# Rotary attention, plain float32 scores: the PV matmuls of a pair's first head in five portions from step 9 instead of four from step 10

## The chip, the cores and the metric

The program runs on one core of a Trainium2 chip. The metric is device time in microseconds (us), the median of several executions; the kernel before was timed in three. One further execution was profiled, and the rows below are from that one.

## The reference, cut to what matters

The kernel computes a two-layer sequence block with residuals in float32. The change touches only its first part, an attention of 16 heads of width 64 over 2 batches of 1024 tokens:

```python
q, k, v = to_heads(xn @ w_qkv)                      # 2 x 16 x 1024 x 64
q, k = rope(q), rope(k)                             # all tokens but the first
dots = einsum('bhqd,bhkd->bhqk', q, k) * 64**-0.5   # 1024 x 1024 for each head
attn = softmax(dots)
out = einsum('bhqk,bhkd->bhqd', attn, v)            # "PV" below
x = x + out @ w_out
```

Routed experts, a block-wise masked attention and a channel mix follow. They are the same instructions in both kernels.

## The kernel before, in words

Heads are worked through in pairs: 8 pairs for each of 2 batches, 16 in all. A pair has a first head "a" and a second head "b". The names in the trace and in the order end in that letter: `k_halvesa`, `q_twicea`, `probs_Ta`, `v_repa`, `wo_cura`.

A pair takes 16 steps (`slot` in the code, `SLOTS = 16`), one for each tile of 128 query rows: steps 0 to 7 for head a, 8 to 15 for head b. The step number inside its half is `r = s % 8`. Every engine runs its own list of these steps, written out by hand, and they meet in semaphores. In step s:

- TensorE (PE) makes the scores of tile s + 1 (`scores`, two matmuls at L434), into one of two PSUM buffers in turn. It first waits until the exponentials of tile s - 1, which sit in that buffer, are taken.
- VectorE (DVE) takes the row maximum of tile s + 1 (`row_max`, L641), then turns the exponentials of tile s in 32 x 32 blocks into `probs_T` (`turn_blocks`, L647).
- ScalarE (ACT) takes the exponentials of tile s + 1 with that maximum as bias (`exponentials`, L556).

Other work is placed in fixed steps. The PV matmuls of a finished head (`values`, L446) need all 8 turned tiles of that head, so they stand in the other half: head b of the pair before in steps 2 to 5, head a of this pair in steps 10 to 13 (`PV_SLOTS = (2, 3, 4, 5)` in terms of r). A head has 16 key steps, each of 8 matmuls of 32 rows by 64 columns that go to four row groups; a portion is 4 key steps, 32 matmuls. All of them add up in the four banks of `acc`. Ahead of its first portion PE waits for four things: the turned tiles (`probs_turned`), the values (`v_loaded`), the banks free of the last group's projection (`out_kept`, counted by ACT's `keep_projected`, L568) and free of the last projected item (`item_kept`). After the last portion ACT copies `acc` to `attn_T` (`keep_attention`, L562), and in r = 6 and 7 PE multiplies by the output weights (`project_out`, L454) while ACT scales the result (`keep_projected`). The projections of q, k and v for a later pair ("items", L421 and L426) use two of the same banks, in steps 14, 15, 0, 6 and 7. The item of step 14 waits for the first half of `keep_attention`.

The steps are rolled into a hardware loop from step 10 (`LOOP_FROM`) to step 9 of the next pair, 15 times. Steps 0 to 9 of the first pair stand ahead of the loop, steps 10 to 15 of the last behind it, and then a tail with head b's last PV. So the backward branch of each engine (L216) stands between step 9 and step 10.

Of the kernel before, what the change touches and what calls it, by code (L numbers as in the profile page):

```python
# [139 lines left out]
def rotary_attention(nc, core, x, affine, rope, w_qkv, w_out, sw, sb_, w1, sort, slots_x, v_rows):  # L140
# [5 lines left out]
    with ExitStack() as st:  # L146
# [4 lines left out]
        KB, KB_HALF = N // 32, N // 64  # L151
# [48 lines left out]
        PLACED, V_PARTS, ITEMS = 64, 64, 6  # L200
        ITEM_SLOTS = {14: (2, (0,)), 15: (2, (1,)), 0: (1, (2, 3)), 6: (1, (4,)), 7: (1, (5,))}
        FIRST_ITEM_SLOTS = {0: (1, (0,)), 1: (1, (1,)), 2: (1, (2,)), 3: (1, (3,)), 6: (1, (4,)), 7: (1, (5,))}
        PV_SLOTS = (2, 3, 4, 5)
        OUT_SLOTS = (6, 7)
        LOOP_FROM = 10

        def count(p, per_pair, c):

            it, k = p
            return k * per_pair + c if it is None else it * per_pair + (k * per_pair + c)  # L210
# [19 lines left out]
        def items_at(s, first, last, tail):  # L230

            return (0, ()) if tail or last else (FIRST_ITEM_SLOTS if first else ITEM_SLOTS).get(s, (0, ()))

        def group_before(s, first, tail):

            return not (first and s < TB) and not (tail and s >= TB)

        with nc.Block() as block:
# [180 lines left out]
            def _(pe):  # L419
                def project_T(i, half, to, xn=xn_cur):  # L420
                    nc.tensor.matmul(to, w_cur[:, i, :], xn[:, half * 512:half * 512 + 512],  # L421
                                     start=True, stop=True).then_inc(item_ready, 1)
# [7 lines left out]
                def scores(s):  # L430
                    h, tile = s // TB, s % TB
                    for half in range(2):
                        rows = slice(64 * half, 64 * half + 64)
                        last = nc.tensor.matmul(score_ps[s % 2][:, half * 512:half * 512 + 512], q_twice[h][rows, tile * P:tile * P + P],  # L434
                                                k_halves[h][rows, :], start=True, stop=True)
                    last.then_inc(scores_ready, 1)

                def values(h, steps, done):

                    for i in steps:  # L440
                        for c in range(2):
                            block_ = i + KB_HALF * c
                            v_block = block_ % 4 * TB + block_ // 4
                            for a in range(4):
                                rows = slice(32 * a, 32 * a + 32)
                                ins = nc.tensor.matmul(acc_ps[64 * c:64 * c + 64, a, 0:TB * 32], v_rep[h][rows, v_block, :], probs_T[h][rows, block_, :],  # L446
                                                       start=i == 0, stop=i == KB_HALF - 1)
                    if done:
                        ins.then_inc(pv_done, 1)
# [8 lines left out]
                def slot(p, s, first=False, last=False, tail=False):  # L458
                    h, r = s // TB, s % TB
                    if not tail and not (last and s == SLOTS - 1):  # L460
                        if not (first and s == 0):
                            pe.wait_ge(probs_ready, count(p, SLOTS, s))
                        if s == TB - 1:
                            pe.wait_ge(operands_placed[1], count(p, PLACED, PLACED))
                        if s == SLOTS - 1:
                            pe.wait_ge(operands_placed[0], count(p, PLACED, 2 * PLACED))
                        scores((s + 1) % SLOTS)
                    if r in PV_SLOTS and group_before(s, first, tail):
                        if r == PV_SLOTS[0]:
                            pe.wait_ge(probs_turned, count(p, SLOTS, TB * h))  # L470
                            pe.wait_ge(v_loaded[1 - h], count(p, V_PARTS, V_PARTS * h))
                            pe.wait_ge(out_kept, count(p, 4, 2 * h))
                            pe.wait_ge(item_kept, ITEMS * (PAIRS + 1) if tail else count(p, ITEMS, (ITEMS + 4, 2 * ITEMS)[h]))
                        chunk = KB_HALF // len(PV_SLOTS)
                        k = PV_SLOTS.index(r)
                        values(1 - h, range(k * chunk, k * chunk + chunk), r == PV_SLOTS[-1])
                        if tail and r == PV_SLOTS[-1]:
                            pe.wait_ge(probs_ready, SLOTS * PAIRS)
                            turn_next(0)
                    ahead, items = items_at(s, first, last, tail)  # L480
                    for j in items:
                        if first:
                            pe.wait_ge(item_kept, ITEMS + max(j - 1, 0))
                        elif j in (2, 3):
                            pe.wait_ge(item_kept, count(p, ITEMS, ITEMS + j - 1))
                        elif j in (0, 1):
                            pe.wait_ge(attn_kept, count(p, 4, 1))
                        else:
                            pe.wait_ge(attn_kept, count(p, 4, -1))
                        if j == 0:  # L490
                            pe.wait_ge(w_loaded, count(p, 16, 16 * ahead + 16))
                            pe.wait_ge(xn_loaded, count(p, 16, 16 * ahead))
                        to = acc_ps[:, 2 + j % 2, :]
                        if j < 4:
                            project_T(j // 2, j % 2, to)
                        else:
                            project_v(j - 4, to)
                    if r in OUT_SLOTS and group_before(s, first, tail):
                        pe.wait_ge(attn_kept, count(p, 4, 2 * h))
                        pe.wait_ge(wo_loaded[1 - h], count(p, 32, 32 * h))  # L500
                        project_out(1 - h, OUT_SLOTS.index(r))
# [10 lines left out]
                def turn_next(b):  # L512
                    for q in (2 * b, 2 * b + 1):
                        pe.wait_ge(xn_ready, 4 + q + 1)
                        for t in range(4):
                            ins = nc.tensor.transpose(score_ps[b][:, q % 2 * 512 + t * P:q % 2 * 512 + t * P + P], next_xn[:, 4 * q + t, :], core.ident[:])
                        ins.then_inc(xnT_ready, 1)
# [28 lines left out]
            def _(act):  # L546
# [8 lines left out]
                def exponentials(s):  # L555
                    nc.scalar.activation(probs[s % 2][:], score_ps[s % 2][:], ACT.Exp, bias=negmax[:, s:s + 1],  # L556
                                         accum_out=den[:, s:s + 1]).then_inc(probs_ready, 1)
# [13 lines left out]
                def slot(p, s, first=False, last=False, tail=False):  # L571
                    h, r = s // TB, s % TB
                    if not tail and not (last and s == SLOTS - 1):
                        act.wait_ge(negmax_ready, count(p, SLOTS, s + 2))
                        if not (first and s == 0):
                            act.wait_ge(probs_turned, count(p, SLOTS, s))
                        exponentials((s + 1) % SLOTS)
                    if tail and r == PV_SLOTS[0] and group_before(s, first, tail):
                        take_next_root(0)
                    if r == PV_SLOTS[-1] and group_before(s, first, tail):  # L580
                        act.wait_ge(pv_done, count(p, 2, h))
                        act.wait_ge(projected, count(p, 4, 2 * h))
                        keep_attention()
                    ahead, items = items_at(s, first, last, tail)
                    for j in items:
                        act.wait_ge(item_ready, count(p, ITEMS, ITEMS * ahead + j + 1))
                        if j in (0, 2):
                            act.wait_ge(summed[j // 2], count(p, 1, ahead))
                        if j == 4:
                            act.wait_ge(v_stored, count(p, V_PARTS, V_PARTS))  # L590
                        keep_item(j, acc_ps[:, 2 + j % 2, :])
                    if r in OUT_SLOTS and group_before(s, first, tail) and not tail:
                        j = OUT_SLOTS.index(r)
                        act.wait_ge(rden_ready[1 - h], count(p, 1, h + 1))
                        act.wait_ge(added, count(p, 4, 2 * h - 1 + j))
                        act.wait_ge(projected, count(p, 4, 2 * h + 1 + j))
                        keep_projected(1 - h, j)
# [1217 lines left out]
```

## Time and profile before

| | us |
|---|---|
| Median of 3 executions | 1252.92 |
| Lowest and highest | 1250.69, 1259.73 |
| The profiled execution, its own time | 1253.61 |
| Its span, first to last instruction | 1251.8 |
| One pair, from the scores of step 10 to those of the next pair's step 10, in most pairs | 43.86 |

Engines run side by side, so their busy times overlap. A timeline row has a start, the time to the end of the last of the merged instructions, the engine, the line and the operation, and in brackets how long the engine was idle before it and what released it. A float32 matmul shows as two records on PE, so a portion of 32 matmuls reads x64. Some records are missing from a trace. "PEld" rows are weight loads and run beside PE.

### The profile page before, as it was taken

Reading aid. Unit: us, or ns where it says so; the run is one execution under the profiler, and the core shown is the slowest. Engines: PE = TensorE matmul, PEld = TensorE weight load, DVE = VectorE, ACT = ScalarE, POOL = GpSimd, SP = SyncE. Lnnn points to the kernel's source line nnn. Section 1 sums busy time; section 2 is a strip of 40 time slices with the busy share of each in tenths; the row PEclk is TensorE's granted clock in tenths of the full one; section 3 lists DMA queues with packets and bytes.
Section 4 is the critical chain, followed back from the end, with each engine's and each line's share of the span. In section 5 each row is a group of like instructions: output and inputs, shape, how many; then the busy total and the mean of one; then the engine's idle time right before and its main releaser. Section 6 shows DMA issues by size and latency. Waiting matters only on the chain. (4 is left out here: it accounts for less than half of the span.)

```text
span 1251.8 us, 33665 instructions
## 1 busy us (share of the span) xinstructions
PE 1098.1 (88%) x13139; PEld 634.6 (51%) x13139; DVE 915.1 (73%) x1381; ACT 702.5 (56%) x1329; POOL 363.9 (29%) x239
## 2 busy tenths in 40 slices
PE   3899999999999999999999983936999999989875
PEld 2354555555455555555545563935645455554434
DVE  5888888888888888888888875445856666666326
ACT  2566576666657566666665746523155554555633
POOL 0542563354255236425524604740000000000000
PEclk8999999999999999999999995978579898898987
DMA  6865556555555655556655534122451110110001
GB/s 177 228 140 141 138 132 157 134 137 134 142 139 131 150 134 134 130 136 151 136 140 132 134 112 135 53 74 83 156 169 52 52 48 23 35 53 18 3 7 34
DMA packets 65898, 138.15 MB, mean 110 GB/s; under 512 B 13249, under 2 KB 33634, under 8 KB 61746
## 3 DMA queue, kind: packets, MB, share of 16 engines
q1 hardware_dynamic: 63986, 132.87, 42.0%
q0 software_dynamic: 1856, 4.52, 1.2%
q8 instruction: 35, 0.57, 0.2%
q14 instruction: 21, 0.17, 0.0%
HBM read 62.77 MB, written 22.41 MB: 68 GB/s over the span
## 5 line engine op out<-in xcount | busy, mean ns | idle before, releaser
L556 ACT ACTIVATE a_probs<-a_score,a_negmax 128x1024 f32<-128x1024 f32 x256 | 285.4, 1115 | 265.2 <-DVE a_negmax L641 265.2
L641 DVE TENSOR_REDUCE a_negmax<-a_score 128x1 f32<-128x1024 f32 x256 | 309.7, 1210 | 109.1 <-PE a_score L434 109.1
L1554 DVE TENSOR_REDUCE a_lowest<-a_score 128x1 f32<-128x512 f32 (+3 forms) x320 | 181.9, 630 | 85.7 <-PE a_score L1442 44.7
L1524 ACT ACTIVATE a_probs_T<-a_score_T 128x1024 f32<-128x1024 f32 (+1 forms) x192 | 146.5, 810 | 137.4 <-PE a_score_T L1418 98.8
L400 POOL TENSOR_TENSOR residual<-residual,a_scaled 128x512 f32<-128x512 f32 x62 | 78.9, 1273 | 352.8 <-ACT a_scaled L568 352.8
L434 PE MATMUL a_score<-a_k_halvesb,a_q_twiceb 64*128 64x512 f32 x512 | 140.9, 637 | 27.9 <-ACT a_probs L556 27.9
L647 DVE STREAM_TRANSPOSE a_probs_Tb<-a_probs 128x1024 f32<-128x1024 f32 x128 | 157.0, 1227 | 0.1
L647 DVE STREAM_TRANSPOSE a_probs_Ta<-a_probs 128x1024 f32<-128x1024 f32 x128 | 156.9, 1226 | 0.0
L434 PE MATMUL a_score<-a_k_halvesa,a_q_twicea 64*128 64x512 f32 x512 | 142.0, 642 | 12.9 <-DMA a_k_halvesa<-a_k_turned 11.1
L446 PE MATMUL a_acc<-a_probs_Ta,a_v_repa 32*64 32x256 f32 x4096 | 131.8, 391 | 0.0
L446 PE MATMUL a_acc<-a_probs_Tb,a_v_repb 32*64 32x256 f32 x4096 | 126.1, 380 | 2.6 <-ACT a_scaled L568 2.6
L446 PEld LDWEIGHTS a_acc<-a_probs_Ta,a_v_repa 32*64 32x64 f32 x4096 | 88.4, 134 | 61.9 <-issue 48.9
L446 PEld LDWEIGHTS a_acc<-a_probs_Tb,a_v_repb 32*64 32x64 f32 x4096 | 87.4, 131 | 59.3 <-issue 36.9
L1438 PE MATMUL a_score<-a_k_cur,a_q_still 61*128 61x512 f32 (+3 forms) x320 | 105.0, 441 | 8.5 <-DVE a_lowest L1554 6.8
L1384 POOL COPY a_v_pad<-a_v_den 128x288 f32<-128x288 f32 x8 | 3.6, 453 | 298.5 <-PE a_out L1461 298.5
L385 POOL TENSOR_TENSOR shared<-shared,a_tables 128x1024 f32<-128x1024 f32 x32 | 75.8, 2369 | 45.8 <-DMA shared<-shared 45.8
L1457 PE MATMUL a_out<-a_probs_T,a_v_pad 128*32 128x512 f32 (+3 forms) x768 | 86.8, 575 | 0.1
L434 PEld LDWEIGHTS a_score<-a_k_halvesb,a_q_twiceb 64*128 64x128 f32 x512 | 40.0, 186 | 78.9 <-ACT a_probs L556 48.4
L1418 PE MATMUL a_score_T<-a_q_moving,a_k_cur 61*128 61x512 f32 (+3 forms) x320 | 70.5, 399 | 8.1 <-ACT a_probs_T L1524 8.1
L386 POOL TENSOR_TENSOR shared<-shared,a_tables 128x1024 f32<-128x1024 f32 x32 | 75.8, 2368 | 0.0
L434 PEld LDWEIGHTS a_score<-a_k_halvesa,a_q_twicea 64*128 64x128 f32 x512 | 40.4, 187 | 64.4 <-issue 41.6
L1438 PEld LDWEIGHTS a_score<-a_k_cur,a_q_still 61*128 61x128 f32 x320 | 54.2, 211 | 36.9 <-DVE a_lowest L1554 29.2
(232 smaller groups left out, 1462.2 us busy)
## 6 DMA issues: line engine op xcount, KB each, us to landing
shared<-shared SPq DMA_DIRECT2D x136, 128.0 KB, 2.3
a_v_repa<-rows_v SPq DMA_DIRECT2D x64, 256.0 KB, 4.4
a_v_repb<-rows_v SPq DMA_DIRECT2D x64, 256.0 KB, 4.7
a_xn_cur<-normed_T SPq DMA_DIRECT2D x17, 512.0 KB, 3.3
rows_v<-a_v_stage SPq DMA_DIRECT2D x68, 128.0 KB, 2.4
a_q_twicea<-a_q_turned SPq DMA_DIRECT2D x32, 256.0 KB, 3.5
a_q_twiceb<-a_q_turned SPq DMA_DIRECT2D x32, 256.0 KB, 3.3
a_k_halvesa<-a_k_turned SPq DMA_DIRECT2D x32, 128.0 KB, 3.6
```

The costliest lines, as they stand in the source:

```text
L385: nc.gpsimd.tensor_tensor(raw[i][:], raw[i][:], tables[:, 0, :], ALU.mult).then_inc(rotated[i], 1)
L386: nc.gpsimd.tensor_tensor(rot[i][:], rot[i][:], tables[:, 1, :], ALU.mult).then_inc(rotated[i], 1)
L400: nc.gpsimd.tensor_tensor(rows, rows, scaled[j][:], ALU.add).then_inc(added, 1)
L434: last = nc.tensor.matmul(score_ps[s % 2][:, half * 512:half * 512 + 512], q_twice[h][rows, tile * P:tile * P + P], k_halves[h][rows, :], ...
L446: ins = nc.tensor.matmul(acc_ps[64 * c:64 * c + 64, a, 0:TB * 32], v_rep[h][rows, v_block, :], probs_T[h][rows, block_, :], start=i == 0, ...
L556: nc.scalar.activation(probs[s % 2][:], score_ps[s % 2][:], ACT.Exp, bias=negmax[:, s:s + 1], accum_out=den[:, s:s + 1]).then_inc(probs_re ...
L641: nc.vector.tensor_reduce(negmax[:, s:s + 1], score_ps[s % 2][:], axis=AX.X, op=ALU.max, negate=True)\
L647: nc.vector.transpose(out=probs_T[h][:, :, 32 * tile:32 * tile + 32], in_=probs[s % 2][:].rearrange("p (b k) -> p b k", b=KB))\
L1438: ins = nc.tensor.matmul(score_ps[n % 3][:, at:at + rest], q_still[m % 2][hp][rows, t * P:t * P + P], k_cur[m % 3][hp][rows, lo * P:lo * P ...
L1457: ins = nc.tensor.matmul(out_ps[32 * h:32 * h + 32, lo - 512 * half:512], v_pad[:, kt, h, :], probs_T[n % 4][:, h, 0:hi - lo], start=kt == ...
L1524: nc.scalar.activation(probs_T[k % 4][:, 2 * hp:2 * hp + 2, 0:hi - lo], score_T_ps[n % 2][:, :, 0:hi - lo], ACT.Exp).then_inc(pair_free, 1)
L1554: nc.vector.tensor_reduce(to, src, axis=AX.X, op=ALU.max, negate=True).then_inc(bank_free, 1)
```

## The change

The table of PV steps gets an entry for each half. Head b's PV stays in r = 2 to 5 with 4 key steps each. Head a's PV now takes five portions, in steps 9 to 13 (r = 1 to 5): 4 key steps in step 9 and 3 in each of steps 10 to 13. PE's four waits ahead of the first portion move with it. ACT's `keep_attention` stays behind step 13. The matmuls, their operands and their order within a head are the same.

```diff
-        PV_SLOTS = (2, 3, 4, 5)
+        PV_STEPS = [{2: range(0, 4), 3: range(4, 8), 4: range(8, 12), 5: range(12, 16)},
+                    {1: range(0, 4), 2: range(4, 7), 3: range(7, 10), 4: range(10, 13), 5: range(13, 16)}]
+        PV_FIRST, PV_LAST = (2, 1), 5
...
-                    if r in PV_SLOTS and group_before(s, first, tail):
-                        if r == PV_SLOTS[0]:
+                    if r in PV_STEPS[h] and group_before(s, first, tail):
+                        if r == PV_FIRST[h]:
                             pe.wait_ge(probs_turned, count(p, SLOTS, TB * h))
                             pe.wait_ge(v_loaded[1 - h], count(p, V_PARTS, V_PARTS * h))
                             pe.wait_ge(out_kept, count(p, 4, 2 * h))
                             pe.wait_ge(item_kept, ITEMS * (PAIRS + 1) if tail else count(p, ITEMS, (ITEMS + 4, 2 * ITEMS)[h]))
-                        chunk = KB_HALF // len(PV_SLOTS)
-                        k = PV_SLOTS.index(r)
-                        values(1 - h, range(k * chunk, k * chunk + chunk), r == PV_SLOTS[-1])
-                        if tail and r == PV_SLOTS[-1]:
+                        values(1 - h, PV_STEPS[h][r], r == PV_LAST)
+                        if tail and r == PV_LAST:
```

Two more lines, on ACT, only name the same steps in the new terms. Line numbers of the changed kernel are two higher from here on (L434 is L436, L446 is L448, the loop's L216 is L218).

On PE, at the end of the loop's body, step 9 and the backward branch, before. `score0` and `score1` are the two score buffers; a bracket names the semaphores that the instruction waits for.

```order
L434 MATMUL a0_score0<-a0_k_halvesb,a0_q_twiceb 128x512 [waits a0_probs_ready]
L434 MATMUL a0_score0<-a0_k_halvesb,a0_q_twiceb 128x512
L216 REGISTER_ALU
L216 COMPARE_AND_BRANCH
L434 MATMUL a0_score1<-a0_k_halvesb,a0_q_twiceb 128x512 [waits a0_probs_ready]
```

The same place in the changed kernel:

```order
L436 MATMUL a0_score0<-a0_k_halvesb,a0_q_twiceb 128x512 [waits a0_probs_ready]
L436 MATMUL a0_score0<-a0_k_halvesb,a0_q_twiceb 128x512
L474 REGISTER_ALU [waits a0_v_a_loaded,a0_probs_turned]
L475 REGISTER_ALU [waits a0_out_kept]
L448 MATMUL a0_acc<-a0_probs_Ta,a0_v_repa 64x256 [waits a0_item_kept]
L448 MATMUL a0_acc<-a0_probs_Ta,a0_v_repa 64x256 x31
L218 REGISTER_ALU
L218 COMPARE_AND_BRANCH
L436 MATMUL a0_score1<-a0_k_halvesb,a0_q_twiceb 128x512 [waits a0_probs_ready]
```

Between the scores of step 9 and the branch there now stand the waits of the first portion and its 32 matmuls; the branch has PV ahead of it where it had scores.

On PE, at the start of the loop's body, steps 10 and 11, before:

```order
L434 MATMUL a0_score1<-a0_k_halvesb,a0_q_twiceb 128x512
L470 REGISTER_ALU
L471 ISA [waits a0_probs_turned]
L472 ISA [waits a0_v_a_loaded]
L473 ISA [waits a0_out_kept]
L446 MATMUL a0_acc<-a0_probs_Ta,a0_v_repa 64x256 [waits a0_item_kept]
L446 MATMUL a0_acc<-a0_probs_Ta,a0_v_repa 64x256 x31
L462 REGISTER_ALU
L434 MATMUL a0_score0<-a0_k_halvesb,a0_q_twiceb 128x512 [waits a0_probs_ready]
```

The same place in the changed kernel:

```order
L436 MATMUL a0_score1<-a0_k_halvesb,a0_q_twiceb 128x512
L448 MATMUL a0_acc<-a0_probs_Ta,a0_v_repa 64x256 x24
L464 REGISTER_ALU
L436 MATMUL a0_score0<-a0_k_halvesb,a0_q_twiceb 128x512 [waits a0_probs_ready]
```

Step 10 has lost the four waits, and its portion is 24 matmuls long; steps 11 to 13 read the same way. The other engines' lists are as before but for line numbers.

## Rows read from the trace of the kernel before

**Rows 1.** Two whole pairs, step 10 to step 10: busy us of each engine, PEclk, DMA share, GB/s.

```profile
452.99:496.85 43.86, 41.82 (x633) 22.84 (x633) 37.43 (x35) 28.30 (x58) 19.07 (x10) 1.00 0.59 139
407.49:452.99 45.50, 43.46 (x632) 23.69 (x633) 37.55 (x35) 28.30 (x58) 19.08 (x10) 0.96 0.57 134
```

**Rows 2.** Timeline of one pair, steps 8 to 10 of PE, ACT, DVE: start, us, engine, operation.

```profile
449.30 1.99 PE L434 MATMUL a_score<-a_k_halvesb,a_q_twiceb 64*128 64x512 f32 x8
450.27 1.14 ACT L568 ACTIVATE a_scaled<-a_acc,a_rdenb 128x128 f32<-128x128 f32 x4
...
451.73 1.11 ACT L556 ACTIVATE a_probs<-a_score,a_negmax 128x1024 f32<-128x1024 f32 x1 [0.32 <-DVE a_negmax L641]
...
452.99 1.13 PE L434 MATMUL a_score<-a_k_halvesb,a_q_twiceb 64*128 64x512 f32 x4 [1.71 <-ACT a_probs L556]
...
453.98 1.19 DVE L647 STREAM_TRANSPOSE a_probs_Tb<-a_probs 128x1024 f32<-128x1024 f32 x1
...
454.05 1.98 PE L446 MATMUL a_acc<-a_probs_Ta,a_v_repa 32*64 32x256 f32 x64
...
455.10 1.19 DVE L641 TENSOR_REDUCE a_negmax<-a_score 128x1 f32<-128x1024 f32 x1
...
455.96 1.13 PE L434 MATMUL a_score<-a_k_halvesb,a_q_twiceb 64*128 64x512 f32 x4
456.20 1.23 DVE L647 STREAM_TRANSPOSE a_probs_Tb<-a_probs 128x1024 f32<-128x1024 f32 x1
...
457.35 1.19 DVE L641 TENSOR_REDUCE a_negmax<-a_score 128x1 f32<-128x1024 f32 x1
```

**Rows 3.** Timeline of the same pair, steps 13 and 14.

```profile
461.90 1.13 PE L434 MATMUL a_score<-a_k_halvesb,a_q_twiceb 64*128 64x512 f32 x4
...
463.08 1.22 DVE L641 TENSOR_REDUCE a_negmax<-a_score 128x1 f32<-128x1024 f32 x1 [0.60 <-PE a_score L434]
...
464.34 1.12 ACT L556 ACTIVATE a_probs<-a_score,a_negmax 128x1024 f32<-128x1024 f32 x1 [1.77 <-DVE a_negmax L641]
...
464.88 1.13 PE L434 MATMUL a_score<-a_k_halvesb,a_q_twiceb 64*128 64x512 f32 x4
...
465.44 1.07 ACT L562 ACTIVATE a_attn_T<-a_acc 128x512 f32<-128x512 f32 x2
...
466.25 1.12 PE L421 MATMUL a_acc<-a_xn_cur,a_w_cur 128*128 128x512 f32 x2 [0.25 <-ACT a_attn_T L562]
```

**Rows 4.** Timeline of PE, the three first portions of head a that took longest.

```profile
408.55 3.55 PE L446 MATMUL a_acc<-a_probs_Ta,a_v_repa 32*64 32x256 f32 x64
...
541.76 3.65 PE L446 MATMUL a_acc<-a_probs_Ta,a_v_repa 32*64 32x256 f32 x64
...
718.89 3.28 PE L446 MATMUL a_acc<-a_probs_Ta,a_v_repa 32*64 32x256 f32 x64
```

**Rows 5.** The stretch of the first of these portions, columns as in Rows 1.

```profile
408.50:412.10 3.60, 3.60 (x68) 2.19 (x66) 3.43 (x4) 2.40 (x4) 0.00 (x0) 0.54 0.77 250
```

**Rows 6.** Timeline of the first pair, scores of steps 9 and 10, row maximum after.

```profile
54.33 1.13 PE L434 MATMUL a_score<-a_k_halvesb,a_q_twiceb 64*128 64x512 f32 x4 [1.13 <-ACT a_probs L556]
...
56.58 1.13 PE L434 MATMUL a_score<-a_k_halvesb,a_q_twiceb 64*128 64x512 f32 x4 [1.13 <-ACT a_probs L556]
...
58.69 1.18 DVE L641 TENSOR_REDUCE a_negmax<-a_score 128x1 f32<-128x1024 f32 x1
```

**Rows 7.** Timeline, head b's first portion (step 2) in another pair.

```profile
430.32 1.99 PE L434 MATMUL a_score<-a_k_halvesa,a_q_twicea 64*128 64x512 f32 x8
...
430.89 1.07 ACT L549 ACTIVATE shared<-a_acc 128x512 f32<-128x512 f32 x2
...
432.23 1.98 PE L446 MATMUL a_acc<-a_probs_Tb,a_v_repb 32*64 32x256 f32 x64
...
434.15 1.13 PE L434 MATMUL a_score<-a_k_halvesa,a_q_twicea 64*128 64x512 f32 x4
```

**Rows 8.** Timeline of PE in the tail: a whole head's PV without scores between.

```profile
737.76 7.17 PE L446 MATMUL a_acc<-a_probs_Tb,a_v_repb 32*64 32x256 f32 x256 [2.62 <-ACT a_scaled L568]
744.86 1.09 PE L516 MATMUL a_score<-ident,a_probs_Ta 128*128 128x128 f32 x8
```

**Rows 9.** DMA queues from 160 to 735 us: packets, MB, share of 16 engines.

```profile
q8 instruction: 2, 0.03, 0.0%
q14 instruction: 2, 0.02, 0.0%
```

More of the change, by code:

```diff
@@ L577, in slot @@
                         exponentials((s + 1) % SLOTS)
-                    if tail and r == PV_SLOTS[0] and group_before(s, first, tail):
+                    if tail and r == PV_FIRST[0] and group_before(s, first, tail):
                         take_next_root(0)
-                    if r == PV_SLOTS[-1] and group_before(s, first, tail):
+                    if r == PV_LAST and group_before(s, first, tail):
                         act.wait_ge(pv_done, count(p, 2, h))
```

## The prediction, made before the changed kernel ran

> **What bounds the kernel now.** I began with one pair, taken as a stretch from the scores of step 10 to those of the next pair's step 10 [rows 1]. A pair takes 43.86 us and PE is busy for 41.82 of them at a granted clock of 1.00, DVE for 37.43, ACT for 28.30, POOL for 19.07. So PE sets the pace in the rotary stage, and what is to be had from moving PE's work, without shortening it, is at most its idle 2.04 us. The second row of the group is a pair that took 45.50 at a clock of 0.96; I come back to it.
>
> Next, the timeline of one pair, to see where the 2.04 us lie [rows 2]. PE issues the scores of steps 8 and 9 in one run from 449.30 (x8). In a run, two such scores take 1.91 us until the next PE work (1.91 from 430.32 to 432.23 in another pair, where head b's portion follows at once [rows 7]), so PE is free at 451.21. Step 10's scores start at 452.99 and name their releaser: the exponentials of tile 9, which began at 451.73 and took 1.11. Between lie 1.78 us in which PE has nothing to do, because step 9 has no PV. The row itself reports 1.71. The other idle stretch is 0.25 us ahead of the item of step 14, which waits for ACT's copy of `acc` [rows 3]. These two are 1.96 of the 2.04.
>
> The third view is the stretch of a slow portion. In three of the 16 pairs the first PV portion after the idle 1.71 us takes 3.55, 3.65 and 3.28 us where the usual one takes 1.98 [rows 4, 2]. The granted clock of the first of these stretches is 0.54: nearly all of it at 1.2 GHz instead of 2.4 [rows 5]. What PE did just before, in each of the three, was to stand idle for 1.71 us. The pair of 45.50 us is the one with the first of these portions, 1.64 us longer than the usual 43.86 [rows 1].
>
> **The change part by part.** I follow the undisturbed pair that has its scores of step 8 at 449.30.
>
> *The first portion in step 9.* It needs four semaphores. Tiles 0 to 7 of head a are turned before step 8's transposition starts, the values were loaded during the pair before, and the last item was kept ahead of `keep_projected`. The one that comes last is `out_kept`: `keep_projected` ends at 450.27 + 1.14 = 451.41 [rows 2], 0.20 after PE is free. From an ACT end to PE's start I read 0.15 (452.84 to 452.99, exponentials to scores [rows 2]) and at most 0.27 (431.96 to 432.23, where PE itself came free only then [rows 7]). I take 0.20, so the portion starts at 451.61. A portion of 32 matmuls takes 1.91 until the next scores (454.05 to 455.96), so step 10's scores move from 452.99 to 453.52: 0.53 later. Tile 9's exponentials are long done by then, and this wait is gone.
>
> *The loop's branch* stands behind this portion now. Before, it lay within the 1.78 us of idle time, so that its cost on PE is bounded between 0 and 1.71 us, and not seen. Two rows are near. DVE's own branch lies between the transposition at 453.98 and the row maximum at 455.10, 1.12 apart; the same two inside the loop's body are 1.15 apart (456.20 to 457.35) [rows 2]. And PE passes a register instruction and a satisfied wait between a portion and the next scores without a trace: 432.23 to 434.15 is 1.92 [rows 7]. The portion gives PE's sequencer 1.9 us of queued array work to pass the branch under, so I take 0 and keep 1.71 as the bad end. If that cover failed, each pair would pay the branch in full.
>
> From 160 to 735 us, some 13 passes of the loop on five engines, the two instruction queues moved 4 packets in all [rows 9]: the loop's code is not fetched again at each pass. The page "Runtime: NRT & Kernel Launch" of the Trainium skill (Instruction fetch mechanics) speaks against the change here: a taken branch to code that is not at hand stalls the engine until a DMA has brought it. By that rule the branch would be paid at each pass, as in the third rival below; the trace, with its 4 packets, does not bear that out.
>
> *Steps 10 to 13 with 24 matmuls.* A step with a portion takes 2.97 us now (452.99 to 455.96): 1.06 for the scores and 1.91 for 64 records. In proportion, 48 records take 1.43. The tail shows the other bound: 256 records without scores between take 7.10 us (737.76 to 744.86 [rows 8]), 27.7 ns each, so 1.77 of the 1.91 are the records and 0.14 belong to the change-over; then 48 take 1.47. I take 1.45, and 2.51 for a step. Step 13's scores follow step 10's by three steps: 453.52 + 7.53 = 461.05, where they now stand at 461.90 [rows 3]. That is 0.85 us earlier.
>
> *Can DVE follow?* Its row maximum of step 10's scores starts at 455.10, held by DVE's own order, and its shortest step is 2.25 (455.10 to 457.35). Three steps on, DVE is free at 461.85. Step 13's row maximum starts 1.18 after its scores (461.90 to 463.08), so at 462.23. PE still leads, by 0.38.
>
> *What is late next.* The chain from there runs through other engines: step 13's scores, row maximum, exponentials, then ACT's copy at 465.44 and the item of step 14 at 466.25 [rows 3]. It starts from step 13's scores, so it moves by 0.85 and no more, although PE finishes step 14's scores much earlier: they start at 461.05 + 2.51 = 463.56 and PE is free at 464.62, while the item comes at 465.40. So 0.78 us of PE's idle time comes back there, in place of 0.25. Filling 1.78 us of idle time thus gives 0.85: 0.20 + 0.20 remain ahead of the portion and some 0.5 more in step 14. From the item to step 9 of the next pair PE runs nearly without a gap and every other engine hangs on PE's scores, so the 0.85 carry over whole.
>
> *The sum of the moves.* Fifteen pairs of this kind: 15 x 0.85 = 12.8. In the first pair no projection precedes, PE is free at 54.33 + 1.06 = 55.39, step 10's scores go from 56.58 to 57.30, and three steps of 2.51 for 2.97 bring 1.38 back: 0.66 earlier. DVE allows it (58.69 + 6.75 = 65.44, against 57.30 + 7.53 + 1.18 = 66.01) [rows 6].
>
> *The clock.* Idle stretches of 1.78 us become 0.4 in step 9 and 0.78 in step 14. The slow portions follow the long ones only; in the first pair PE idled twice for 1.13 us, and its first portion was not slow [rows 6, 4]. I take the three as gone: 1.64 for the first by its pair [rows 1], 1.67 and 1.30 for the others against the usual 1.98 [rows 4], together 4.6. The bounds are 0 and 4.6.
>
> Sum: 12.8 + 0.7 + 4.6 = 18.1 us off the profiled execution's 1253.61: 1235.5. That execution lies 0.7 over the median of 1252.92, so the figure holds for a median as well. Work behind the rotary stage is left as it is.
>
> **The rivals.** *The clock's cost stays.* Another gap, in step 14 or in the next stages, finds PE idle at the wrong moment, and three portions or their like run at half clock as before. Then 13.5 us remain: 1240. For it speaks that the idle time per pair falls only from 2.0 to about 1.2 us; against it, the two stretches of 1.13 us that cost nothing.
>
> *Less is won, by a partly open branch or a later first portion.* Each tenth of a microsecond in step 9 costs 1.5 us over 15 pairs. With 0.5 us, 18.1 falls to 10.6, and with the clock's cost kept as well to 6.0: 1243 to 1248, within the 1% which is about what a measurement of this kernel can tell from no change. Against it stand both rows at the branch.
>
> *The branch is paid in full: slower.* One mechanism at one place: PE's backward branch, whose cost the idle time of step 9 hides today. If it takes 1.71 us and the portion does not cover it, step 10's scores come at 455.23, step 13's at 462.76 instead of 461.90, 0.86 later. That is 15 x 0.86 = 12.9 slower, less 0.7 in the first pair, with PE idle as long as before and the clock's cost kept: 1266. It decides from 0.85 us a pass on. Speaking for it: no row shows PE's branch. Against it: DVE's branch, and instruction queues at rest.
>
> *The change does not do what it says* if step 9's portion cannot start before the exponentials of tile 9 are done. Its four semaphores come earlier, so I give this nothing of its own; it lies in the second rival.
>
> **How the numbers follow.** Forecast 0.64, clock kept 0.18, less won 0.12, branch paid 0.06. The forecast's own span: if the portion starts at 451.21 with no wait at all, DVE's 461.85 becomes the bound, the gain per pair is 1.23 and the time 1230; with 0.27 and 1.47 in place of 0.20 and 1.45 it is 0.72 and 1237. The range of 1229 to 1245, with one microsecond more at the low end for the spread of executions, takes in the forecast, the kept clock and the better half of the third case. Faster by over 1% means below 1240.4: 0.64, and two thirds of the kept clock, 0.76. Within 1%: 0.18. Slower by over 1%: 0.06.
>
> **What would show it.** In the changed trace, a pair from step 10 to step 10 should take 43.0 us at clock 1.00. PE's idle 1.71 ahead of step 10's scores should be gone, with some 0.4 ahead of the first portion, released by `keep_projected`, and the item of step 14 should wait about 0.8 for ACT's copy. The portions of 48 records should stand 2.5 us apart, and step 10's scores follow step 9's portion by 1.9; a longer distance there is the branch. No portion of head a should run at a clock of 0.5. I am wrong if idle time appears between step 9's portion and step 10's scores, if DVE's row maximum has no idle time left in steps 11 to 13, or if the clock's dips remain.

## The result, and the profile after

The changed kernel takes 1235.02 us, the median of ten executions (1226.79 to 1237.17), against 1254.05 for the kernel before in ten beside it (1247.70 to 1259.73). The ratio is 0.984, with a 95% interval of 0.981 to 0.987. The forecast was 1235.5, in a range of 1229 to 1245.

One pair of the changed kernel, step 10 to step 10, in the columns of [rows 1]:

```profile
443.79:486.82 43.03, 42.01 (x641) 22.73 (x633) 37.44 (x35) 28.26 (x58) 19.09 (x10) 1.00 0.60 142
```

The pair has become 0.83 us shorter than the undisturbed one before. The work of DVE, ACT and POOL is the same; PE's busy time reads 0.19 longer, with one portion more in the pair. The timeline of the same pair from step 8 on answers to [rows 2] and [rows 3] (start, us, engine, operation; in brackets the idle time and its releaser):

```profile
439.62 1.99 PE L436 MATMUL a_score<-a_k_halvesb,a_q_twiceb 64*128 64x512 f32 x8
...
440.60 1.14 ACT L568 ACTIVATE a_scaled<-a_acc,a_rdenb 128x128 f32<-128x128 f32 x4
...
441.87 1.99 PE L448 MATMUL a_acc<-a_probs_Ta,a_v_repa 32*64 32x256 f32 x64 [0.26 <-ACT a_scaled L568]
...
443.79 1.13 PE L436 MATMUL a_score<-a_k_halvesb,a_q_twiceb 64*128 64x512 f32 x4
...
445.43 1.18 DVE L641 TENSOR_REDUCE a_negmax<-a_score 128x1 f32<-128x1024 f32 x1
...
446.33 1.13 PE L436 MATMUL a_score<-a_k_halvesb,a_q_twiceb 64*128 64x512 f32 x4
...
447.68 1.19 DVE L641 TENSOR_REDUCE a_negmax<-a_score 128x1 f32<-128x1024 f32 x1
...
450.05 1.22 DVE L641 TENSOR_REDUCE a_negmax<-a_score 128x1 f32<-128x1024 f32 x1
...
451.41 1.13 PE L436 MATMUL a_score<-a_k_halvesb,a_q_twiceb 64*128 64x512 f32 x4
...
452.58 1.22 DVE L641 TENSOR_REDUCE a_negmax<-a_score 128x1 f32<-128x1024 f32 x1 [0.17 <-PE a_score L436]
...
453.95 1.13 PE L436 MATMUL a_score<-a_k_halvesb,a_q_twiceb 64*128 64x512 f32 x4
...
454.95 1.07 ACT L562 ACTIVATE a_attn_T<-a_acc 128x512 f32<-128x512 f32 x2
455.12 1.22 DVE L641 TENSOR_REDUCE a_negmax<-a_score 128x1 f32<-128x1024 f32 x1 [0.16 <-PE a_score L436]
455.76 1.12 PE L423 MATMUL a_acc<-a_xn_cur,a_w_cur 128*128 128x512 f32 x2 [0.68 <-ACT a_attn_T L562]
```

The idle 1.71 us ahead of step 10's scores are gone. PE waits 0.26 for `keep_projected` instead, runs the first portion at 441.87, and step 10's scores follow after 1.92 us with the loop's branch between them. Counted from the scores of step 8, the scores of step 10 come at 4.17 (3.69 before), those of step 13 at 11.79 (12.60 before), and the item of step 14 at 16.14 (16.95 before). The item's wait has grown from 0.25 to 0.68.

Where the whole time went can be read from one instruction behind the rotary stage, DVE's sum of the router's logits. First the kernel before, then the changed one (this view gives the time of the first and the last such instruction):

```profile
L756 DVE TENSOR_TENSOR logits<-a_acc,switch_b x1: 293/293/293, 760.3 to 760.3; 128x128 f32<-128x128 f32 x1
```

```profile
L756 DVE TENSOR_TENSOR logits<-a_acc,switch_b x1: 292/292/292, 740.6 to 740.6; 128x128 f32<-128x128 f32 x1
```

They are 19.7 us apart. Of these, 1.19 came before anything that the change touches: step 9's scores of the first pair stood at 54.33 [rows 6] and now stand at 53.14. PE's timeline of the changed kernel's first pair, and of its last:

```profile
53.14 1.13 PE L436 MATMUL a_score<-a_k_halvesb,a_q_twiceb 64*128 64x512 f32 x4 [1.13 <-ACT a_probs L556]
54.62 1.99 PE L448 MATMUL a_acc<-a_probs_Ta,a_v_repa 32*64 32x256 f32 x64 [0.35 <-issue]
56.54 1.13 PE L436 MATMUL a_score<-a_k_halvesb,a_q_twiceb 64*128 64x512 f32 x4
...
702.01 1.13 PE L436 MATMUL a_score<-a_k_halvesb,a_q_twiceb 64*128 64x512 f32 x4
```

The change itself is worth 18.5 us in this pair of executions. From the first pair's step 10 to the last one's, fifteen pairs take 645.47 us (56.54 to 702.01), where they took 661.25 (56.58 to 717.83, 1.06 ahead of the last portion of [rows 4]). That is 15.8 less: 15 x 0.83 = 12.5, and 3.3 for two portions at half clock that have no counterpart now. From there to the logits it is 38.6 instead of 42.5. Before the loop, 1.15 are lost.

The two profiled executions differ by more, 1253.61 against 1227.62, because the stages behind the logits, which are the same instructions, took 485.2 instead of 491.5 us. That part is not put down to the change: a single kernel shows both lengths (last section). The medians, over ten executions of each kernel, differ by 19.0.

### The profile page after: what moved, and what is told of

The parts are those of the page before. It is cut to its first block and busy times, and to the rows that moved or that the text cites. A ratio compares the mean times of both kernels' runs of the same rounds, so it can differ in the third digit from the quotient of the medians.

```text
span 1225.8 us, 33665 instructions
## 1 busy us (share of the span) xinstructions
PE 1090.1 (89%) x13139; PEld 629.3 (51%) x13139; DVE 914.4 (75%) x1381; ACT 701.6 (57%) x1329; POOL 364.2 (30%) x239
## 5 line engine op out<-in xcount | busy, mean ns | idle before, releaser
L436 PE MATMUL a_score<-a_k_halvesa,a_q_twicea 64*128 64x512 f32 x512 | 142.0, 642 | 13.1 <-DMA a_k_halvesa<-a_k_turned 11.2
L436 PE MATMUL a_score<-a_k_halvesb,a_q_twiceb 64*128 64x512 f32 x512 | 140.5, 635 | 1.2 <-ACT a_probs L556 1.1
L448 PE MATMUL a_acc<-a_probs_Ta,a_v_repa 32*64 32x256 f32 x4096 | 131.1, 382 | 4.2 <-ACT a_scaled L568 3.9
L448 PE MATMUL a_acc<-a_probs_Tb,a_v_repb 32*64 32x256 f32 x4096 | 126.1, 380 | 1.8 <-ACT a_scaled L568 1.8
L448 PEld LDWEIGHTS a_acc<-a_probs_Ta,a_v_repa 32*64 32x64 f32 x4096 | 84.3, 131 | 76.3 <-issue 65.9
L448 PEld LDWEIGHTS a_acc<-a_probs_Tb,a_v_repb 32*64 32x64 f32 x4096 | 87.4, 131 | 58.4 <-issue 34.1
L1457 PE MATMUL a_out<-a_probs_T,a_v_pad 128*32 128x512 f32 (+3 forms) x768 | 83.7, 558 | 0.1
L423 PE MATMUL a_acc<-a_xn_cur,a_w_cur 128*128 128x512 f32 x128 | 68.1, 633 | 10.2 <-ACT a_attn_T L562 10.2
L436 PEld LDWEIGHTS a_score<-a_k_halvesa,a_q_twicea 64*128 64x128 f32 x512 | 40.5, 187 | 64.0 <-issue 41.0
```

What stands on the lines that cost most here:

```text
L1457: ins = nc.tensor.matmul(out_ps[32 * h:32 * h + 32, lo - 512 * half:512], v_pad[:, kt, h, :], probs_T[n % 4][:, h, 0:hi - lo], start=kt == ...
```

## The experiments

Every kernel ran beside the kernel before on the same chip. The diffs are against the changed kernel.

**The clock's share.** Fill step 9, move nothing:

```diff
-                    {1: range(0, 4), 2: range(4, 7), 3: range(7, 10), 4: range(10, 13), 5: range(13, 16)}]
+                    {1: range(0, 3), 2: range(0, 4), 3: range(4, 8), 4: range(8, 12), 5: range(12, 16)}]
...
-                                                       start=i == 0, stop=i == KB_HALF - 1)
+                                                       start=i == 0, stop=i == last_step)
...
-                        values(1 - h, PV_STEPS[h][r], r == PV_LAST)
+                        values(1 - h, PV_STEPS[h][r], r == PV_LAST, 2 if (h, r) == (1, 1) else KB_HALF - 1)
```

> The kernel before, with the first three key steps of head a's PV done once more, ahead, in step 9 (24 matmuls whose sums are overwritten by the real first portion in step 10): PE's idle time is filled, nothing is moved out of steps 10 to 13. It tells the clock's share of the gain from that of the schedule. Theory one, the half-clock portions come from the idle time of step 9: no portion of head a runs at a clock near 0.5, the usual pair keeps 43.9 us (43.86 plus about 0.07, since step 10's scores start at 441.87 + 1.48 relative to scores of step 8 at 439.62, 0.04 to 0.1 later than before), and the total falls by 3 to 5 us against the kernel before. Rival, the half-clock portions come from elsewhere: two to four of them remain and the total is the same or 1 us longer.

Measured: 1246.24 us, ratio 0.9936 (0.991 to 0.9962). That is 8 us less by the ratio and 6.7 by the medians, more than the 3 to 5 expected, though the interval reaches down to 5. One pair, and PE's timeline of the first pair:

```profile
453.56:497.46 43.90, 43.30 (x689) 23.85 (x681) 37.44 (x35) 28.30 (x58) 19.12 (x10) 1.00 0.59 139
```

```profile
55.48 2.87 PE L448 MATMUL a_acc<-a_probs_Ta,a_v_repa 32*64 32x256 f32 x48 [1.40 <-DVE a_probs_Tb L647]
58.28 1.31 PE L436 MATMUL a_score<-a_k_halvesb,a_q_twiceb 64*128 64x512 f32 x4
```

The pair keeps its 43.9 us, as both theories said, and all fourteen distances between pairs inside the loop are 43.90: no portion there ran at half clock. So the kernel became faster with 48 extra records per pair that do no useful work. But the first pair's added portion did run slow (2.87 where 1.55 is usual), after 1.13 and 1.40 us of idle time, and step 10's scores of that pair came 5.32 us after step 9's, 3.1 later than the 2.25 before. From there to the logits 4.7 us were won, so that 1.6 remain of the filling in the profiled execution. This was the slowest of the five, at 1251.41; what the others won beyond that, no profile places.

**Where the chain hangs.** Two splits of the same 16 key steps. The first added line is 3, 3, 3, 3, 4 and puts one key step less ahead of step 13's scores; the second is 4, 4, 3, 3, 2 and puts one more there:

```diff
-                    {1: range(0, 4), 2: range(4, 7), 3: range(7, 10), 4: range(10, 13), 5: range(13, 16)}]
+                    {1: range(0, 3), 2: range(3, 6), 3: range(6, 9), 4: range(9, 12), 5: range(12, 16)}]
...
+                    {1: range(0, 4), 2: range(4, 8), 3: range(8, 11), 4: range(11, 14), 5: range(14, 16)}]
```

> The changed kernel with portions of 3, 3, 3, 3 and 4 key steps in steps 9 to 13. Theory one, the pair is set by the start of step 13's scores (from them hang row maximum, exponentials, the copy of acc and step 14's item): one key step less lies ahead of them, so they come 0.43 us earlier, DVE just follows, a pair takes 42.6 us instead of 43.03, and the kernel is 6 us faster than the changed one, about 1229 or a ratio of 0.980 to the kernel before. Rival, the gain is the idle time that step 9's portion fills: a portion of 3 fills 0.43 us less, so 6 us slower than the changed kernel, about 1241, ratio 0.990.

Measured: 1225.54 us, ratio 0.9794 (0.9763 to 0.9824). One pair, and PE's item of step 14 in it:

```profile
440.18:482.81 42.63, 42.01 (x641) 22.72 (x633) 37.19 (x35) 28.27 (x58) 19.08 (x10) 1.00 0.61 143
```

```profile
452.18 1.12 PE L423 MATMUL a_acc<-a_xn_cur,a_w_cur 128*128 128x512 f32 x2 [0.28 <-ACT a_attn_T L562]
```

> The changed kernel with portions of 4, 4, 3, 3 and 2 key steps. Theory one (the start of step 13's scores sets the pair): one key step more ahead of them, 0.43 us later, a pair of 43.46 us, 6.5 us slower than the changed kernel, about 1241, and the idle time ahead of step 14's item grows from 0.68 to about 1.5 us. Rival (filled idle time in step 9): the same 4 key steps stand in step 9, so the same time as the changed kernel, 1235.

Measured: 1241.97 us, ratio 0.9919 (0.9898 to 0.994). The same two views:

```profile
448.58:492.04 43.46, 42.01 (x641) 22.72 (x633) 37.43 (x35) 28.37 (x58) 19.07 (x10) 1.00 0.59 140
```

```profile
460.98 1.12 PE L423 MATMUL a_acc<-a_xn_cur,a_w_cur 128*128 128x512 f32 x2 [1.11 <-ACT a_attn_T L562]
```

Less in step 9 and more in step 13 is faster; the same in step 9 and less in step 13 is slower. Pairs of 42.63 and 43.46 us are what the start of step 13's scores gives (42.6 and 43.46 expected), and the filled idle time of step 9 does not explain either. Only the wait of the second was over-expected (1.5, measured 1.11, which is 0.68 and the 0.43 of one key step).

**Take the chain away.** Four portions of four from step 9, with ACT's copy of `acc` behind step 12, and then the same split with the copy left behind step 13. The last two lines are the condition for the copy on ACT, of the early and of the late kernel:

```diff
-                    {1: range(0, 4), 2: range(4, 7), 3: range(7, 10), 4: range(10, 13), 5: range(13, 16)}]
-        PV_FIRST, PV_LAST = (2, 1), 5
+                    {1: range(0, 4), 2: range(4, 8), 3: range(8, 12), 4: range(12, 16)}]
+        PV_FIRST, PV_LAST = (2, 1), (5, 4)
...
-                    if r == PV_LAST and group_before(s, first, tail):
+                    if r == PV_LAST[h] and group_before(s, first, tail):
...
+                    if r == 5 and group_before(s, first, tail):
```

> Head a's PV in four portions of four key steps from step 9, steps 9 to 12, and with it ACT's copy of acc behind step 12 instead of 13. Theory one: the copy no longer hangs on step 13's exponentials, the item of step 14 finds it done, PE's 0.68 us idle there vanish. Step 13's scores come 3 x 2.97 after step 10's, step 14's 1.06 after them, the item 1.06 after those: 0.94 earlier than now, a pair of 42.1 us, 14 us faster than the changed kernel, about 1221, ratio 0.974. Rival: without PV in step 13 DVE and ACT become late (row maximum of steps 15 and 0 is held by DVE's order), the idle time moves to the scores of steps 14 to 1, and the time is that of the changed kernel, 1235, or up to 5 us over it.

> Portions of 4, 4, 4 and 4 from step 9, with ACT's copy of acc left behind step 13: the two halves of the earlier run apart. Step 9 is filled as in the changed kernel, but all 16 key steps stand ahead of step 13's scores. Theory one (the copy and step 14's item hang on the exponentials of step 13): three steps of 2.97 instead of 2.54 us, so step 13's scores and the item come 1.29 later than in the changed kernel, a pair takes 44.3 us, longer than the 43.86 of the kernel before, and PE idles about 2 us ahead of the item. In time 15 x 0.46 = 7 us over the kernel before, less the 4 to 5 us of half-clock portions if these stay away: 1253 to 1259, ratio 1.000 to 1.006. Rival (what counts is that step 9's idle time is filled): the same as the changed kernel, ratio 0.985.

Measured, early copy: 1228.75 us, ratio 0.9824 (0.9808 to 0.984). One pair, a stretch of 4 us in steps 15 to 1, and PE's timeline of that stretch:

```profile
437.87:480.26 42.39, 42.05 (x641) 22.80 (x633) 37.41 (x35) 28.08 (x58) 19.09 (x10) 1.00 0.62 144
```

```profile
455.00:459.00 4.00, 4.00 (x12) 0.91 (x11) 3.13 (x3) 3.90 (x11) 1.84 (x2) 1.00 0.53 122
```

```profile
454.72 2.25 PE L423 MATMUL a_acc<-a_xn_cur,a_w_cur 128*128 128x512 f32 x4
...
456.90 2.20 PE L436 MATMUL a_score<-a_k_halvesa,a_q_twicea 64*128 64x512 f32 x8
```

Measured, late copy: 1257.59 us, ratio 1.003 (1.0012 to 1.0049). One pair, and PE's item of step 14:

```profile
456.37:500.69 44.32, 41.62 (x632) 22.97 (x632) 37.43 (x35) 28.41 (x58) 19.09 (x11) 1.00 0.58 138
```

```profile
471.55 1.12 PE L423 MATMUL a_acc<-a_xn_cur,a_w_cur 128*128 128x512 f32 x2 [2.36 <-ACT a_attn_T L562]
```

The two differ in the place of one copy on ACT, and in 1.93 us a pair. With the late copy, step 9 is filled as fully as in the changed kernel and the pair is longer than before the change, at 44.32 as expected; the idle time has only moved to the item. This settles that filling the idle time is not by itself what gains. The early copy misses its 42.1 by 0.3 a pair, and its 1221 by 8 us. In the stretch after step 15 ACT is busy for 3.90 of 4 us and DVE for 3.13, and two pieces of PE's work take 0.27 and 0.21 us longer than usual there (1.98 and 1.99). So ACT seems to be the late engine, where the rival had put the delay down to DVE's order; the rows name no releaser, and this is argued, not shown.

**Which split is best.** The three again, side by side:

> The changed kernel itself, once more, beside the two better splits on the same chip. Both theories: about 1235, ratio 0.985 to the kernel before; a pair of 43.03 us in every run, whatever the total.

> Portions of 3, 3, 3, 3 and 4 again. By the start of step 13's scores: 15 pairs of 42.60 instead of 43.03 us are 6.4 us less than the changed kernel on the same chip, ratio to before about 0.980. Rival: the 9.5 us by which it was faster in its first runs were chance of the later stages' clock, and it is the same as the changed kernel within 2 us.

> Portions of 4, 4, 4 and 4 from step 9 with the copy behind step 12, again. Its pairs of 42.39 us are 0.21 shorter than those of the split 3, 3, 3, 3, 4, so by the rotary stage it is 3 us faster than that one and 9.6 us faster than the changed kernel, ratio about 0.977. Rival: the stages behind, at the same instructions, run at another clock after it and take those 3 us, and the two splits are the same or it is the slower one by 3 us, as its first runs had it.

Measured: the changed kernel 1232.56 us (ratio 0.9847, 0.982 to 0.9874), the split 3, 3, 3, 3, 4 1228.82 (0.981, 0.9786 to 0.9835), the split 4, 4, 4, 4 with the early copy 1228.63 (0.9799, 0.9773 to 0.9825). The pairs are as before: 43.03, 42.60 and 42.38. Both splits beat the kernel before by more than the changed one does, by their medians here 3.7 and 3.9 us under it; the intervals of their ratios still overlap the changed kernel's. Expected were 6.4 and 9.6 us. Between the two nothing can be told, although 15 pairs should part them by 3 us.

The rival put this down to the stages behind the rotary stage, which do vary by twice that from execution to execution. In these two profiled executions, though, they took the same 491.4 us, and at the logits (737.9 and 738.5) the split with the shorter pairs was already 0.6 behind. It starts the loop 2.9 us later, wins 4.1 from the first pair's step 10 to the last one's, and loses 1.8 from there to the logits. The tail shows where: head b's last PV, 256 records with nothing else to run between. First the split 3, 3, 3, 3, 4 in its earlier run, then the same in this one, then the split 4, 4, 4, 4 with the early copy:

```profile
712.38 7.17 PE L448 MATMUL a_acc<-a_probs_Tb,a_v_repb 32*64 32x256 f32 x256 [2.20 <-ACT a_scaled L568]
```

```profile
713.68 8.85 PE L448 MATMUL a_acc<-a_probs_Tb,a_v_repb 32*64 32x256 f32 x256 [2.21 <-ACT a_scaled L568]
```

```profile
713.07 10.01 PE L448 MATMUL a_acc<-a_probs_Tb,a_v_repb 32*64 32x256 f32 x256 [4.25 <-ACT a_scaled L568]
```

The granted clock over these stretches is 1.00, 0.81 and 0.71. The split 4, 4, 4, 4 idles 4.25 us ahead of its tail, and the tail ran slow in both of its profiled executions (8.85 us in the earlier one). But the other split's tail ran slow once too, after the same 2.2 us of idle time as when it did not. In the first pair the first portions of both ran slow in this run (2.60 and 3.59 us).

**The branch.**

```diff
-        LOOP_FROM = 10
+        LOOP_FROM = 9
```

> The changed kernel with the hardware loop from step 9 to step 8 (LOOP_FROM = 9), so that PE's backward branch stands between the scores of step 8 and those of step 9, with one pair of score matmuls (about 0.85 us of array work) ahead of it instead of a portion of PV. If the branch costs nothing that shows, the scores of step 9 follow those of step 8 at 0.85 to 0.95 us, a pair stays at 43.0 us and the total in the range of the changed kernel. Rival, the branch costs something and the portion covers it in the changed kernel: the distance grows by that cost, 0.1 to 1.7 us; what of it exceeds the 0.26 us that PE waits in step 9 anyway lengthens the pair.

Measured: 1234.97 us, one execution. PE's timeline around the branch, which now lies inside the first row, and one pair:

```profile
440.13 1.99 PE L436 MATMUL a_score<-a_k_halvesb,a_q_twiceb 64*128 64x512 f32 x8
442.38 1.99 PE L448 MATMUL a_acc<-a_probs_Ta,a_v_repa 32*64 32x256 f32 x64 [0.26 <-ACT a_scaled L568]
444.30 1.13 PE L436 MATMUL a_score<-a_k_halvesb,a_q_twiceb 64*128 64x512 f32 x4
```

```profile
444.30:487.33 43.03, 42.01 (x641) 22.73 (x633) 37.44 (x35) 28.26 (x58) 19.07 (x10) 1.00 0.60 142
```

The two scores run through as one row of 1.99 us, as in [rows 2], with the branch between them. It costs nothing that shows, even behind less than 1 us of queued work.

## Where the prediction was right, and where not

**The bound.** PE sets the pace and its idle time was the most to be had. Right for the changed kernel; with the early copy ACT seems to take a part.

**The first portion.** Forecast 2.31 us after step 8's scores, measured 2.25, behind `keep_projected` as named. It costs step 10's scores 0.48 instead of 0.53.

**The branch.** Forecast at 0: 1.92 us from portion to scores, where 1.91 is the array's time. The third rival, a branch paid in full, is out. Between 145 and 700 us, some 13 passes, the instruction queues of the changed kernel moved 1 packet. The page "Runtime: NRT & Kernel Launch" of the Trainium skill (Instruction fetch mechanics) says that a taken branch to code that is not at hand stalls the engine for a DMA; the trace shows no such stall in this loop.

**The steps of 24 matmuls.** Forecast 2.51 us, measured 2.54 (443.79 to 446.33), a little above the upper bound of 2.53. This takes back what the earlier start gave, and step 13's scores come 0.81 earlier instead of 0.85.

**What is late next.** The item of step 14 moved by 0.81 and waits 0.68 (0.78 forecast): step 13's scores set it, as the splits show. This step carried the forecast: 1.78 us of idle time filled are 0.83 us won a pair, where 0.85 was forecast.

**DVE.** Its row maxima keep up, with 0.17 us of idle time ahead of step 13's, where a margin of 0.38 was forecast, and 0.16 ahead of step 14's. In steps 11 and 12 no idle time stands ahead of them (447.68 and 450.05). That was to be a sign of being wrong; it came, and cost the pair nothing that shows. In the split 3, 3, 3, 3, 4 the idle time ahead of step 13's is gone as well.

**First pair and end.** Two terms were mis-sized, in opposite directions. In the first pair step 10's scores came 3.40 us after step 9's (2.25 before), 1.15 later where 0.72 was forecast, since the portion started 0.42 late (0.35 of it idle with no releaser in the profile). The sum let this portion start as soon as PE is free; that the values were loaded a pair earlier holds for later pairs only. The run with the loop from step 9 works through the first pair in the same order, and there the wait names the load of the values, which probably holds for the changed kernel too:

```profile
55.06 1.99 PE L448 MATMUL a_acc<-a_probs_Ta,a_v_repa 32*64 32x256 f32 x64 [0.69 <-DMA a_v_repa<-rows_v]
```

From the last pair's step 10 to the logits some 3.8 us were won. Four steps that are 0.43 shorter give 1.7; the sum had three of them, 1.38, booked with the first pair. The third slow portion [rows 4] with the scores behind it gives 1.6. The rest, 0.4, is one later portion of the kernel before. PE's timeline there:

```profile
722.10 1.47 PE L434 MATMUL a_score<-a_k_halvesb,a_q_twiceb 64*128 64x512 f32 x4
...
729.44 2.42 PE L446 MATMUL a_acc<-a_probs_Ta,a_v_repa 32*64 32x256 f32 x64
```

The scores took 1.47 us behind the slow portion where 1.13 is usual. The portion ran at a granted clock of 1.00; why it took 2.42 us, and not 1.98, stays open.

**The clock.** Forecast 4.6 us from three slow portions; in the profiled execution all three are gone, worth 3.3 in the loop and 1.6 behind it. The sum of 18.1 stands against 18.5 up to the logits, and the median lies within 0.5 us of the forecast. That is luck in part: errors of 0.3 to 0.4 us in both directions cancel, and executions of the changed kernel spread over 10 us.

From the second pair on, the half clock stayed away from the filled step 9: in the ten traces of kernels with PV in step 9, none of the 150 portions there ran slow, behind 0.25 to 0.38 us of idle time. In the one trace of the kernel before, 3 of the 15 first portions behind 1.71 us did. The reason given, that slow portions follow long idle time, is still not enough. With the late copy PE idled 2.36 us in fifteen pairs, longer than the 1.71 before, and one of the fifteen pieces that followed ran slow. In the first pair, 0.69 us of idle time stood ahead of a slow portion in one run of the split 3, 3, 3, 3, 4, and ahead of one of usual length in the run above. First the late copy, then that split:

```profile
70.95 2.07 PE L423 MATMUL a_acc<-a_xn_cur,a_w_cur 128*128 128x512 f32 x2 [2.36 <-ACT a_attn_T L562]
```

```profile
54.87 2.60 PE L448 MATMUL a_acc<-a_probs_Ta,a_v_repa 32*64 32x256 f32 x48 [0.69 <-issue]
```

And the argument that two stretches of 1.13 us are harmless fell with the filling experiment: in three of the ten traces the first pair's first portion ran slow. What decides is open. So the term of the clock came out in this execution, but filling step 9 does not rid these kernels of slow portions in the first pair and the tail.

## What to carry to other kernels

When idle time of the bounding engine is filled with its own later work, look for the next event that waits on something else, and count only by how much that event moves: here 0.83 of 1.78 us. The work that is moved should be taken from ahead of the step on which that event hangs, or the event itself moved: one copy placed a step earlier or later made 1.93 us a pair. What shorter passes win can be lost at the ends of the loop, so those are read too. Compare two profiles stage by stage before a difference of totals is put down to a change.

## What the runs showed of the hardware

The block-wise attention behind the rotary stage, with the same instructions, takes near 293.6 us in five of the eleven profiled executions and near 300.0 in five others; one shows 297.9. Its score matmuls in the kernel before, and in two executions of the split 3, 3, 3, 3, 4 (first and last start at the end of the part before the semicolon):

```profile
L1418 PE MATMUL a_score_T<-a_q_moving,a_k_cur x320: 269/388/792, 903.3 to 1203.2; 61*128 61x512 f32 x64, 61*128 61x384 f32 x32, 61*128 61x256 f32 x32, 61*128 61x128 f32 x32
```

```profile
L1418 PE MATMUL a_score_T<-a_q_moving,a_k_cur x320: 269/386/792, 877.7 to 1171.4; 61*128 61x512 f32 x64, 61*128 61x384 f32 x32, 61*128 61x256 f32 x32, 61*128 61x128 f32 x32
```

```profile
L1418 PE MATMUL a_score_T<-a_q_moving,a_k_cur x320: 269/387/792, 880.7 to 1180.7; 61*128 61x512 f32 x64, 61*128 61x384 f32 x32, 61*128 61x256 f32 x32, 61*128 61x128 f32 x32
```

That is 299.9, 293.7 and 300.0 us, the last two from one kernel. Over all stages behind the logits the granted clock of these two reads 0.85 and 0.84:

```profile
734.90:1220.00 485.10, 396.29 (x2939) 248.61 (x2939) 283.97 (x703) 238.09 (x388) 58.10 (x72) 0.85 0.21 63
```

```profile
737.90:1229.30 491.40, 401.83 (x2939) 250.95 (x2939) 284.75 (x703) 238.29 (x388) 58.20 (x72) 0.84 0.20 62
```

The 6.3 us are about half of the spread that the kernel before and the changed kernel show between their executions. What chooses between the two was not tried.
